# Logit pairs of a graph-attention kernel as one single-pass product over upper and lower rows

## The diff under test

Each coefficient row is now doubled, so that a stage's tile holds four rows per head: `f1`, `f1`, `f2`, `f2`. ScalarE copies the tile into an fp32r buffer (the upper part); VectorE then writes over it, through a select column: the odd rows become the lower part (`f` minus the upper part), the even rows the negated upper part. From that buffer ScalarE makes the key operand and the query operand by one scale-and-bias activation each, with 1 in the rows of the other coefficient. The pair product runs over these four rows in fp32r instead of two rows in fp32. The waits go with it: the pairs wait for ScalarE's operands, and the next batch's upper copy for the pairs before. The assignment of tiles to banks, the pipeline's numbering (`DEPTH` 7 to 4) and the lists of all engines are laid out anew; of the lists, only the part around the pairs is shown.

```diff
 BANKS = (
-    (("f2", 2), ("e2_", 2), ("e1", 1), ("t1_0", 1), ("t1_3", 1), ("s4", 3), ("m0", 2),),
-    (("a", 3), ("wh01", 1), ("q", 3), ("y", 2), ("s3", 3), ("av3", 1), ("m1", 2),),
-    (("t3_6", 4), ("e3", 1), ("av1", 1), ("xt", 2), ("a3", 4), ("t3_4", 3),),
-    (("f", 1), ("o1", 4), ("k", 3), ("av0", 1), ("m3_0", 4), ("s7", 3),),
-    (("t3_5", 4), ("e2", 1), ("wh10", 1), ("s0", 3), ("t3_0", 3), ("t3_1", 3), ("t3_3", 3),),
-    (("t3_7", 4), ("e0", 1), ("t2_", 2), ("av_", 2), ("hid", 2), ("s2", 3), ("t1_2", 1), ("av2", 1), ("t3_2", 3),
-     ("w2_0", 1),),
-    (("wh00", 1), ("o", 4), ("t1_1", 1), ("s1", 3), ("wh11", 1), ("s5", 3),),
-    (("w2_1", 2), ("o0", 4), ("x2t", 3), ("x3t", 4), ("v", 3), ("m3_1", 4), ("s6", 3),),
+    (("t3_0", 3), ("s5", 3), ("t3_6", 3), ("t2_", 1), ("av_", 1), ("wh10", 0), ("m3_0", 3),),
+    (("s4", 3), ("w2_1", 1), ("e2", 0), ("hid", 1), ("wh11", 0), ("m3_1", 3),),
+    (("a3", 4), ("t3_3", 3), ("t3_4", 3), ("f2", 1), ("e3", 0), ("s1", 2), ("t1_3", 0),),
+    (("av2", 1), ("s6", 3), ("t3_5", 3), ("t3_7", 3), ("wh01", 0), ("x3t", 3), ("t1_2", 0),),
+    (("t3_1", 3), ("s7", 3), ("o0", 3), ("wh00", 0), ("t1_0", 0), ("s0", 2), ("av1", 0),),
+    (("xt", 2), ("m0", 2), ("f", 0), ("e1", 0), ("k", 2), ("y", 1), ("s3", 2),),
+    (("v", 3), ("t3_2", 3), ("w2_0", 1), ("a", 2), ("e2_", 1), ("o1", 3), ("o", 3), ("t1_1", 0), ("av0", 0),),
+    (("av3", 1), ("m1", 2), ("e0", 0), ("x2t", 2), ("q", 2), ("s2", 2),),
 )
 
-DEPTH = 7
+DEPTH = 4
...
-        return self.read[self.place[tile][0]], self.count(tile, b) - 1
+        r, earlier = self.place[tile][0], self.count(tile, b) - 1
+        if earlier == 0 and r == self.setup_bank:
+
+            return self.setup_taken
+        return self.read[r], earlier
...
-        select = sb("select_s", [P, 4])
+        select = sb("select_s", [P, 5])
...
-        g_query, g_key = sb("g_query", [P, N]), sb("g_key", [P, N])
+        g_query, g_key = lower_sb("g_query", [P, N]), sb("g_key", [P, N], F32R)
-        g2_query, g2_key = sb("g2_query", [P, N]), sb("g2_key", [P, N])
+        g2_query, g2_key = [sb(n, [P, N], F32R) for n in ("g2_query", "g2_key")]
-        coeff2 = sb("coeff2", [P, T, 2])
+        coeff2 = sb("coeff2", [P, T, 4])
...
-        wa = g_query[:].rearrange("p (k n) -> p k n", k=K)
+        wa = given["g_query"][:].rearrange("p (k n) -> p k n", k=K)
...
-        coefficient_bank = banks.bank[7]
+        banks.setup_bank = 0
+        coefficient_bank = banks.bank[banks.setup_bank]
...
+        banks.setup_taken = (wa2_ready, 1)
...
+            def coefficients_upper(b, tile, n, both, used, done):
+                wait(act, banks.filled(tile, b))
+                wait(act, used)
+                nc.scalar.activation(both[0:n], banks.ap(tile)[0:n, 0:N], ACT.Copy).then_inc(done, 1)
+
+            def coefficients_upper_1(b):
+                if b == 0:
+
+                    act.wait_ge(wa_ready, 1)
+                coefficients_upper(b, "f", P, g_query, banks.filled("e3", b - 1), g_hi)
+
+            def coefficients_upper_2(b):
+                coefficients_upper(b, "f2", 4, g2_query, banks.filled("e2_", b - 1), g2_hi)
+
+            def query_key(b, tile, n, both, gk, done):
+
+                wait(act, banks.was_read(tile, b))
+                nc.scalar.activation(gk[0:n], both[0:n].bitcast(F32), ACT.Identity, bias=select[0:n, 4:5], scale=select[0:n, 3:4])
+                nc.scalar.activation(both[0:n], both[0:n].bitcast(F32), ACT.Identity, bias=select[0:n, 2:3], scale=select[0:n, 1:2])\
+                    .then_inc(done, 1)
+
+            def query_key_1(b):
+                if b == 0:
+                    act.wait_ge(loaded_adj, 16 * N_ADJ)
+                query_key(b, "f", P, g_query, g_key, g_ready)
+
+            def query_key_2(b):
+                query_key(b, "f2", 4, g2_query, g2_key, g2_ready)
...
-                step(nc.vector.tensor_copy(wa.rearrange("p k (h c) -> p k h c", h=H)[:, :, :, 0:2],
-                                           coefficient_bank[:, 0:4 * H].rearrange("p (k h c) -> p k h c", k=K, h=H)))
+                places = given["g_query"][:].rearrange("p (g z) -> p g z", z=32)[:, :, 0:4]
+                products = coefficient_bank[:, 0:4 * H].rearrange("p (g c) -> p g c", c=2)
+                step(nc.vector.tensor_copy(places.rearrange("p g (c r) -> p g c r", r=2),
+                                           products.unsqueeze(3).broadcast_to([P, K * H, 2, 2])))
...
-                nc.vector.tensor_copy(coeff2[:, t], banks.ap(f"w2_{t}")[:, D:D + 2])
+                nc.vector.tensor_copy(coeff2[:, t].rearrange("p (c r) -> p c r", r=2),
+                                      banks.ap(f"w2_{t}")[:, D:D + 2].unsqueeze(2).broadcast_to([P, 2, 2]))
...
-            def coefficients(b, tile, n, gq, gk, used, ready):
-
-                wait(dve, banks.filled(tile, b))
-                wait(dve, used)
-                turned = banks.ap(tile)[0:n, 0:N]
-                nc.vector.tensor_scalar(gq[0:n], turned, select[0:n, 0:1], select[0:n, 1:2], ALU.mult, ALU.add)
-                nc.vector.tensor_scalar(gk[0:n], turned, select[0:n, 2:3], select[0:n, 3:4], ALU.mult, ALU.add)\
+            def coefficients_lower(b, tile, n, both, hi_ready):
+
+                wait(dve, hi_ready)
+                nc.vector.scalar_tensor_tensor(out=both[0:n], in0=banks.ap(tile)[0:n, 0:N], scalar=select[0:n, 0:1],
+                                               in1=both[0:n].bitcast(F32), op0=ALU.mult, op1=ALU.subtract)\
                     .then_inc(banks.was_read(tile, b)[0], 1)
...
-            def coefficients_1(b):
+            def coefficients_lower_1(b):
                 if b == 0:
                     dve.wait_ge(loaded_adj, 16 * N_ADJ)
-                coefficients(b, "f", P, g_query, g_key, banks.filled("e3", b - 1), g_ready)
-
-            def coefficients_2(b):
-                coefficients(b, "f2", 2, g2_query, g2_key, banks.filled("e2_", b - 1), g2_ready)
+                coefficients_lower(b, "f", P, g_query, (g_hi, b + 1))
+
+            def coefficients_lower_2(b):
+                coefficients_lower(b, "f2", 4, g2_query, (g2_hi, b + 1))
...
             def pairs_1(b):
-                wait(pe, banks.was_read("f", b))
+                pe.wait_ge(g_ready, b + 1)
                 for h in range(H):
                     wait(pe, banks.vacant(f"e{h}", b))
                 for t in range(T):
                     for h in range(H):
                         at = 32 * h
-                        ins = nc.tensor.matmul(banks.half(f"e{h}")[:, t], g_query[at:at + 2, rows_cut(t)], g_key[at:at + 2, :],
+                        ins = nc.tensor.matmul(banks.half(f"e{h}")[:, t], g_query[at:at + 4, rows_cut(t)], g_key[at:at + 4, :],
                                                start=True, stop=True, tile_position=(at, 0))
                         if t == T - 1:
                             ins.then_inc(banks.filled(f"e{h}", b)[0], 1)
 
             def pairs_2(b):
-                wait(pe, banks.was_read("f2", b))
+                pe.wait_ge(g2_ready, b + 1)
                 wait(pe, banks.vacant("e2_", b))
                 for t in range(T):
-                    ins = nc.tensor.matmul(banks.half("e2_")[:, t], g2_query[0:2, rows_cut(t)], g2_key[0:2, :],
+                    ins = nc.tensor.matmul(banks.half("e2_")[:, t], g2_query[0:4, rows_cut(t)], g2_key[0:4, :],
                                            start=True, stop=True, tile_position=(0, 0))
                 ins.then_inc(banks.filled("e2_", b)[0], 1)
...
-                    ins = nc.tensor.transpose(banks.ap("f2")[0:2, rows_cut(t)], coeff2[:, t], ident[:])
+                    ins = nc.tensor.transpose(banks.ap("f2")[0:4, rows_cut(t)], coeff2[:, t], ident[:])
...
             def iteration(i):
...
+                on(i, 1, project_2, 1)
+                on(i, 2, aggregate_1)
+                on(i, 3, turn_3, 5)
+                on(i, 1, coeff_rows_2)
+                on(i, 0, coeff_rows_1)
+                on(i, 3, attend_3, 0)
+                on(i, 3, turn_3, 6)
+                on(i, 3, turn_3, 7)
+                on(i, 1, pairs_2)
+                on(i, 0, project_1, 0, 0)
+                on(i, 0, pairs_1)
+                on(i, 3, attend_3, 1)
+                on(i, 0, project_1, 0, 1)
...
             def iteration(i):
...
+                on(i, 3, probs_t_3, 4)
+                on(i, 1, feats2_upper, 1)
+                on(i, 1, coefficients_upper_2)
+                on(i, 3, probs_t_3, 5)
+                on(i, 0, coefficients_upper_1)
                 on(i, 4, variance, 4)
+                on(i, 1, query_key_2)
+                on(i, 3, att_copy, 0)
+                on(i, 2, variance, 2)
+                on(i, 3, probs_t_3, 6)
+                on(i, 0, query_key_1)
+                once(i, 0, s_l1)
+                on(i, 3, probs_t_3, 7)
+                on(i, 1, leaky_2)
+                on(i, 1, exp_2)
...
             def iteration(i):
...
```

(290 more changed lines are left out.)

51 lines of the change are left out of this document (removed).

## The computation

```python
def _gat_heads(x, adj, W, a):                 # x: [B,N,F], W: [H,F,O], a: [H,2O]
    Wh = jnp.einsum('bnf,hfo->bhno', x, W)
    f1 = jnp.einsum('bhno,ho->bhn', Wh, a[:, :O])
    f2 = jnp.einsum('bhno,ho->bhn', Wh, a[:, O:])
    e = f1[:, :, :, None] + f2[:, :, None, :]           # the logit pairs
    e = jnp.where(e > 0, e, 0.01 * e)
    e = jnp.where(adj[None, None] > 0, e, -1e9)
    return jnp.einsum('bhnm,bhmo->bhno', jax.nn.softmax(e, axis=-1), Wh)

# layer 0
h = jax.nn.elu(_gat_heads(x, adj, W_heads, a_heads))    # 4 heads
out = jax.nn.elu(_gat_heads(h, adj, W_out[None], a_out[None])[:, 0])   # 1 head
y = relu(out @ w1 + b1) @ w2 + b2 + out                  # then layer norm
# layers 1 and 3: deg * (x @ Wi + b) + adj @ (x @ Wj); layer 2: attention with 8 heads
# after each layer: x = layernorm(x + layer(x))
```

## Baseline

| what | value |
| --- | --- |
| time, median of 3 runs | 1744.0 us (1741.2 to 1749.4) |
| profiled execution: time, span | 1741.75 us, 1740.0 us |
| TensorE (PE) busy | 1676.8 us, 96% of the span |
| VectorE (DVE) busy | 1354.3 us, 78% |
| ScalarE (ACT) busy | 1304.3 us, 75% |
| GpSimd (POOL) busy | 990.8 us, 57% |
| chain that ended last | PE 94% |
| mean granted TensorE clock | 0.988 of full speed |

### One profiled run, no edit

How to read it: one execution, slowest core, us unless ns; L and a number is a source line. 1 busy time by engine, 2 the same in 40 slices (tenths; PEclk the granted TensorE clock), 3 DMA queues, 4 the chain that set the end, 5 groups by cost and what they waited for, 6 DMA issues and landing times.

```text
span 1740.0 us, 41150 instructions
## 1 busy us (share of the span) xinstructions
PE 1676.8 (96%) x13504; PEld 1470.2 (84%) x13504; DVE 1354.3 (78%) x4566; ACT 1304.3 (75%) x3563; POOL 990.8 (57%) x937
## 2 busy tenths in 40 slices
PE   6889999999999999999999999999999999999985
PEld 5668898888898888889888888988888988888864
DVE  4467788877888887788888778888778888877864
ACT  4558788777778777777877777887777787777753
POOL 1346665555666555666555566655556665556642
PEclk9889999999999999999999999999999999999998
DMA  6000000000000000000000000000000000000000
GB/s 210 1 13 14 14 20 20 19 8 20 17 17 20 20 17 10 20 14 20 20 20 8 20 20 14 20 20 20 8 20 14 20 20 20 8 20 20 8 13 13
DMA packets 34368, 36.14 MB, mean 21 GB/s; under 512 B 2416, under 2 KB 33520, under 8 KB 34160
## 3 DMA queue, kind: packets, MB, share of 16 engines
q1 hardware_dynamic: 32416, 31.93, 5.7%
q10 hardware_dynamic: 1744, 1.58, 0.3%
HBM read 25.12 MB, written 8.39 MB: 19 GB/s over the span
## 4 chain that ended last, share of the span: by engine, by line
PE 94%; issue 1%; DVE 1%; POOL 1%; ACT 1%; DMA 1%; ACTq 0%; POOLq 0%; DVEq 0%
PE bank L1126 54%; PE bank L1143 13%; PE bank L1267 4%; PE bank L1317 4%; PE bank L1248 3%; PE bank L1303 3%; PE bank L1330 3%; PE bank L1236 3%; PE bank L1169 2%; PE bank L1178 2%; PE bank L1250 2%; DMA a_cols<-in_a_columns_dram 1%; PE bank L1106 0%; PE bank L1226 0%; POOL p L336 0%
## 5 line engine op out<-in xcount | busy, mean ns | idle before, releaser
L336 POOL TENSOR_TENSOR p<-p,inv 128x512 f32<-128x512 f32 x416 | 433.8, 1050 | 380.2 <-DVE inv L850 376.2
L493 ACT ACTIVATE p<-p,nmax 128x256 f32<-128x256 f32 x832 | 414.1, 502 | 8.8 <-DVE nmax L816 6.6
L1143 PE MATMUL bank<-ident_s,p 128*128 128x128 f32 x1664 | 245.0, 276 | 6.5 <-POOL p L336 6.2
L1143 PEld LDWEIGHTS bank<-ident_s,p 128*128 128x128 f32 x1664 | 192.8, 142 | 45.2 <-issue 24.5
L534 ACT ACTIVATE pt<-bank 128x512 f32<-128x512 f32 x256 | 152.4, 596 | 91.6 <-PE bank L1143 89.6
L816 DVE CUSTOM_DVE_ANT_0 p<-bank,att_mask 128x256 f32<-128x256 f32 x512 | 194.7, 418 | 25.7 <-PE bank L1143 21.5
L370 POOL TENSOR_TENSOR heads_l<-elu,heads_h 128x512 fp32r<-128x512 f32 x128 | 163.3, 1298 | 78.8 <-ACT heads_h L552 78.8
L351 POOL TENSOR_TENSOR rstd<-var_eps,minus_half 128x2 f32<-128x2 f32 x160 | 112.2, 701 | 134.8 <-ACT var_eps L470 131.1
L816 DVE CUSTOM_DVE_ANT_0 p<-bank,gat_mask 128x256 f32<-128x256 f32 x320 | 122.8, 420 | 58.9 <-PE bank L1169 39.9
L1126 PE MATMUL bank<-pt_h,feats_h 128*128 128x256 f32 x512 | 153.4, 300 | 8.3 <-DVE pt_l L796 6.8
L493 ACT ACTIVATION_READ_ACCUMULATOR p<-p,nmax 128x1 f32 x832 | 159.6, 192 | 0.0
(11 more groups left out here) (165 smaller groups left out, 5358.8 us busy)
## 6 DMA issues: line engine op xcount, KB each, us to landing
xt_l_given<-in_xt_dram SPq DMA_DIRECT2D x32, 256.0 KB, 2.8
x_s<-in_x_dram SPq DMA_DIRECT2D x32, 256.0 KB, 3.1
out_dram<-x SPq DMA_DIRECT2D x32, 256.0 KB, 2.1
wout_l_given<-in_w_out_dram SPq DMA_DIRECT2D x2, 512.0 KB, 8.5
l_l_given<-in_l_wt_dram SPq DMA_DIRECT2D x4, 256.0 KB, 8.1
rows<-in_row_vectors_dram SPq DMA_DIRECT2D x1, 640.0 KB, 9.0
wh_l_given<-in_w_heads_dram ACTq DMA_DIRECT2D x2, 256.0 KB, 4.3
wh_l_given<-in_w_heads_dram SPq DMA_DIRECT2D x2, 256.0 KB, 3.9
```

The costliest lines, as they stand in the source:

```text
L336: nc.gpsimd.tensor_tensor(probs, probs, spread(inv), ALU.mult).then_inc(done, 1)
L493: last = nc.scalar.activation(probs[:, t], probs[:, t], ACT.Exp, bias=nmax[:, t:t + 1], scale=scale, accum_out=sums[:, t:t + 1])
L1143: ins = nc.tensor.transpose(banks.half(tile)[:, k, rows_cut(t)], src[:, t, rows_cut(k)], ident[:])
```

## Expected

The prediction took TensorE, busy throughout the steady part, to bound the kernel. Its terms were 1744 - 47 (shorter pair blocks) + 10 (waits) = 1707 us; it predicted 1706 us, with a range of 1688 to 1732 us.

## Timing with the edit

The edit saved 1.4% of the run time.

| | before | after |
| --- | --- | --- |
| time, median of 4 runs | 1746.2 us (1741.2 to 1749.4) | 1720.9 us (1718.6 to 1727.6) |
| profiled execution: time, span | 1741.75, 1740.0 us | 1718.58, 1716.8 us |
| one batch in the steady part | 51.28 us | 50.47 us |
| span outside 32 such batches | 99.0 us | 101.9 us |

The kernel became faster by 1.4%: the ratio of the times is 0.9864, with a 95% interval of 0.9826 to 0.9902. "One batch" is the mean distance of the second stage's coefficient transposes over 21 batches of the steady part. The 0.81 us saved there, times 32, are 26 us; start and drain gave back 3 us.

The account below looks back on a forecast made before the run.

Parts of the forecast that it names:

- Time taken from TensorE comes off the end: Steady part: TensorE is busy for all 600.00 us, so time saved there shortens the kernel if other engines follow.
- The blocks fall from 1.13 and 1.15 to 0.40 us, 1.48 us per batch: TensorE's two pair blocks per batch: each becomes two fp32r rounds, removing 47 us over 32 batches.
- ScalarE goes from 78% to some 85%: ScalarE's busy share in the steady part, raised by three added activations per stage, some 2.2 us per batch.
- Short waits before the pairs, 0.3 us per batch: TensorE ahead of the pair products: the new list leaves little room for the operand chain, costing 10 us in all.
- the longer chain: Operands of the pairs: from two VectorE instructions, about 1.0 us, to four on two engines, about 1.6 us plus handovers.
- Start and drain as they are, give or take 8 us: Start and drain of the pipeline: left unchanged in the forecast, with 8 us either way.
- the 2.2 us forecast: ScalarE's added work per batch for both stages: three new activations of about 0.36 us per stage.

## Afterwards

### Why the prediction was right, and where its terms were off

The forecast was 1706 us (its sum gives 1707) in a range of 1688 to 1732 us, faster with a chance of 0.87; the kernel took 1720.9 us, so direction and range held, and the gain was 25 us instead of 38. The misses all went one way: in the profiled executions, whose spans differ by 23 us, 7 us were missing in the pair blocks, the waits were 15 us instead of 10, and start and drain took 3 us more.

**Main cause.** The pair products became shorter on the engine that sets the pace. From start to start of the next block the second stage's pairs went from 1.06 to 0.43 us and the four heads' from 1.08 to 0.44 us, 1.27 us per batch or 40 us in 32 batches. A batch became only 0.81 us shorter, 51.28 to 50.47 us, because in every batch TensorE then waited 0.41 us ahead of the transposes of the second layer norm's output and lost another 0.06 us inside them. With that norm's two instructions moved back ahead of a reciprocal in VectorE's list, and nothing else changed, the transposes came on time, a batch took 50.03 us, and the kernel 1703.9 us.

**Pairs and lists need each other.** Four kernels, medians:

| | fp32 pairs, operands on VectorE | fp32r pairs, operands on ScalarE |
| --- | --- | --- |
| old lists and banks | 1746 us | 1744.6 us |
| new lists and banks | 1761.1 us | 1720.9 us |

The new pairs are worth 40 us in the new lists and nothing measurable in the old ones, with ScalarE's steps where they were put there; other places were not tried. In the old lists the blocks shrank just as much, but the longer operand chain made TensorE wait 0.84 us ahead of the pairs, and a later product of the same stage came 0.38 us later. The new lists by themselves cost 14 us; 9 us of that, 0.28 us per batch, lie again ahead of and in the transposes of the second layer norm's output. The old pairs in the new lists with that norm moved ahead were not run.

**"Time taken from TensorE comes off the end": right.** It was busy for all of a 600 us stretch before the change, and where no new wait arose (1703.9 us) 1.25 of the 1.27 us per batch came through.

**"The blocks fall from 1.13 and 1.15 to 0.40 us, 1.48 us per batch": too much by 0.21 us, 7 us in all.** A block's length in the trace contains the modelled tail of its last matmul, which overlaps the next block. The old blocks' lengths were 0.07 us above their distance from start to start; the new blocks' distance, 0.43 and 0.44 us, is above the 0.40 us. The forecast let the second round of a block start 0.12 us behind the first, as one fp32r product of 128 rows follows another; it starts 0.22 us behind it (815.06 to 815.28 us), and the next block another 0.21 us later. Why it is 0.22 us no run shows. For the old blocks, distances from start to start were in the same timeline.

**"ScalarE goes from 78% to some 85%": right.** It is 84% in the same stretch.

**"Short waits before the pairs, 0.3 us per batch": wrong place, and too little.** In the steady batches of the new TensorE list the pairs don't wait: both blocks follow the matmul ahead at 0.20 and 0.33 us, as before, and the second stage's query operand is done 0.35 us ahead of its pairs (814.71 against 815.06 us). TensorE lost 0.47 us per batch elsewhere, 15 us in all; that 10 us had been put in for waits came near it by luck. The forecast took the longer chain to be felt where its product is used. It was felt later, in order of the lists: ScalarE's added steps hold up the second stage's exponential, the reciprocal on VectorE waits for that, and the layer norm had been put behind the reciprocal. With the key operands made by VectorE instead, the wait shrank by 0.22 us (1712.3 us); with all of ScalarE's added steps out and the fp32 pairs back, by 0.19 us. The other half is the place of the norm itself: the reciprocal releases a GpSimd product that falls on the norm, and its two instructions take 1.45 us instead of 0.74 us. With the key operands on VectorE and the reciprocal put behind the norm that half went away too, but the GpSimd product was then late for TensorE's next step, and the time stayed (1711.6 us). So the wait was ScalarE's load and the order of three instructions together.

**"Start and drain as they are, give or take 8 us": right.** The span outside 32 steady batches went from 99.0 to 101.9 us.

### What to carry to other kernels

When an engine that is always busy gets less to do, look for the next wait not only where the changed product is used, but along the lists of the engines that now do more: what stands behind the longest chain, in order, and has a reader on the busy engine. An independent step goes ahead of a step that waits for another engine, into idle time that is there anyway; here that was worth 17 us, two thirds as much again as the change. Cost blocks on TensorE by the distance of their starts, and judge a faster product and the order around it together: in the one form of each that was run, each alone gained nothing here.

### What was not expected of the hardware

A VectorE norm instruction of 128x256 fp32, from SBUF to SBUF, takes 0.41 us (mean of the 134 in the changed kernel that meet no GpSimd instruction, at most 0.415 us) and about 1.13 us while GpSimd multiplies 128x512 fp32 in SBUF: the second one in the batch shown ends 0.14 us after GpSimd's product (818.92 + 1.45 = 820.37 against 819.03 + 1.20 = 820.23 us). It happened in one place per batch before the change, in three after it. The Trainium skill, in "SBUF — State Buffer", section "Who interferes with whom", says that only the port pair shared by VectorE and GpSimd causes contention, "and it's an exclusive lock". This trace agrees as to the lock, with an instruction that ends right behind the other engine's (0.14 us) rather than one that runs at half speed. That nothing else contends no run here shows.

An activation with a scale and a bias per partition took 0.585 us for 256 columns, the same for 4 as for 128 partitions, where a plain copy from PSUM of the same size took 0.37 us; source and function differ too, and no run takes them apart. The forecast priced all three new activations like the copy. Consecutive ones overlap (these start 0.49 us apart), and ScalarE's busy time grew by 2.1 us per batch (40.3 to 42.4 us), close to the 2.2 us forecast.
